# Eight layers on one core: gathers, one copy and one limit are moved in three of them

### What does this kernel compute?

```python
# every line of the model: x = x + layer(_layernorm(x), ...); B, S, D = 16, 256, 256; the context has 77 tokens
def bit_linear(x, w):                                   # L0_ffn, 256 -> 1024 -> 256
    scale = 127.0 / clip(max(abs(x), axis=-1), 1e-05)
    xq = clip(round(x * scale), -128, 127) / scale      # wq: w rounded to -1, 0, 1 times its mean size
    return einsum('bsd,hd->bsh', xq, wq)
h = bit_linear(x, w1); h = depthwise_conv1d(h, conv_w, conv_b)
h = silu(h); y = bit_linear(h, w2)

# L1_ffn: two of eight experts per token; its weighted rows are added to x
routed = einsum('eth,te->th', expert_out, coef)

# L2_xattn: 16 heads of 16, masked
scores = where(mask == 1, -inf, einsum('bhqd,bhkd->bhqk', qh, kh) * scale)
attn = softmax(scores, axis=-1)
out = einsum('bhqk,bhkd->bhqd', attn, vh)

def fp4_quant_dequant(x):                               # L2_ffn, 256 -> 704 -> 256
    xb = x.reshape(shape[:-1] + (shape[-1] // 16, 16))
    scale = maximum(max(abs(xb), axis=-1, keepdims=True) / 6.0, 1e-12)
    xn = xb / scale
    idx = searchsorted([0.25, 0.75, 1.25, 1.75, 2.5, 3.5, 5.0], abs(xn))
    return ([0.0, 0.5, 1.0, 1.5, 2.0, 3.0, 4.0, 6.0][idx] * sign(xn) * scale).reshape(shape)
h = silu(fp4_linear(x, w_gate)) * fp4_linear(x, w_up)
y = fp4_linear(h, w_down)                               # both operands quantised
```

### What does the change do?

In L2, gather 0 of batch b+3 moves from behind the first scaling to ahead of the norm's power, gathers 1 and 2 from behind the masked keys and the second scaling to right behind the power, and gather 3 from behind the repeated tokens to right behind the first scaling. In L0f, ScalarE makes the high part of batch b+1 ahead of the normalised tiles of batch b+2. In L2f, max(|t|, c) is made by ScalarE as relu(|t| - c) + c, in two more passes that use the tensor's own source as scratch, and VectorE's pass goes. Not shown in the diff: `edge` is filled by two memsets with c and -c, waits on `pads` go from 4 to 6, and every call of `size` gets `edge`.

```diff
@@ -757,14 +757,14 @@
                             keep_back(b - 2, 1)
                     if k == 2 and exists(e):
                         magic_off(e, 0)
-                    if k == 2 and exists(b + 2):
-                        norm.act_xn(a, b + 2, p, lambda a: a.wait_ge(norm.turned, upto(b, 1)))
                     if k == 2 and exists(f):
                         a.wait_ge(norm.turned, upto(f, 1))
                         if second(f):
                             a.wait_ge(h_banked, upto(e, J))
                         a.activation(xt[0][:, q, :, :], c.ps[:, F_BANK, :].rearrange("p (k s) -> p k s", k=KC),
                                      ACT.Copy).then_inc(xt_hi_done, 1)
+                    if k == 2 and exists(b + 2):
+                        norm.act_xn(a, b + 2, p, lambda a: a.wait_ge(norm.turned, upto(b, 1)))
                     if k == 3 and exists(e):
                         round_h(e, q, 1)
@@ -1441,24 +1441,23 @@
                 f, q, g = b + 1, 1 - p, b + 2
                 if exists(b):
                     scale(b, p, 3)
+                if combines:
+                    gather(b + 3, 0)
                 if exists(g):
                     norm.pool_rstd(g_, g, p)
+                if combines:
+                    gather(b + 3, 1)
+                    gather(b + 3, 2)
                 if exists(f):
                     scale(f, q, 0)
                 if combines:
-                    gather(b + 3, 0)
+                    gather(b + 3, 3)
                 if exists(g):
                     diag(g, p)
-                if combines:
-                    gather(b + 3, 1)
                 if exists(f):
                     scale(f, q, 1)
-                if combines:
-                    gather(b + 3, 2)
                 if exists(g):
                     repeat(g, p)
-                if combines:
-                    gather(b + 3, 3)
                 if exists(f):
                     scale(f, q, 2)
@@ -2346,21 +2345,22 @@
         g.wait_ge(self.head_steps, self.value(3, 3))
         g.tensor_tensor(self.t, self.src, self.wide(self.rs), ALU.mult).then_inc(self.divided, 1)
 
-    def size(self, a):
+    def size(self, a, edge):
+
         a.wait_ge(self.divided, self.value(1, 1))
         a.activation(self.m, self.t, ACT.Abs, scale=2.0 ** 22).then_inc(self.sized, 1)
-
-    def magic(self, v):
-        v.wait_ge(self.sized, self.value(1, 1))
-        v.tensor_scalar(self.m, self.m, 1.5 * 2.0 ** 22, None, ALU.max).then_inc(self.tail_steps, 1)
+        a.wait_ge(self.sized, self.value(3, 1))
+        a.activation(self.src, self.m, ACT.Relu, bias=edge[:, 1:2]).then_inc(self.sized, 1)
+        a.wait_ge(self.sized, self.value(3, 2))
+        a.activation(self.m, self.src, ACT.Identity, bias=edge[:, 0:1]).then_inc(self.sized, 1)
 
     def round(self, v):
-        v.wait_ge(self.tail_steps, self.value(2, 1))
+        v.wait_ge(self.sized, self.value(3, 3))
         v.scalar_tensor_tensor(self.t, self.t, 1.0 - 2.0 ** -24, self.m, ALU.mult, ALU.add).then_inc(self.tail_steps, 1)
 
     def finish(self, g, out, held):
 
-        g.wait_ge(self.tail_steps, self.value(2, 2))
+        g.wait_ge(self.tail_steps, self.value(1, 1))
         g.tensor_tensor(self.t, self.t, self.m, ALU.subtract).then_inc(self.off, 1)
         g.wait_ge(self.off, self.value(1, 1))
         held()
@@ -2403,6 +2403,7 @@
         sil = sb("sil", [P, U, HID])
         h = sb("h", [P, U, HID])
         h_am, h_sc, h_rs = sb("h_am", [P, U, NG]), sb("h_sc", [P, U, NG]), sb("h_rs", [P, U, NG])
+        edge = sb("edge", [P, 2])
...
@@ -2574,8 +2577,6 @@
                     elif new.per == 1:
                         v.wait_ge(norm.xn_done, upto(new.b, TB))
                     new.amax(v)
-                if old is not None:
-                    old.magic(v)
                 if new is not None:
                     if new.per == U:
...
@@ -2669,20 +2670,20 @@
             def step(b, p):
                 e, f = b - 1, b + 2
                 if isinstance(b, int) and b == 0:
-                    w_item(5).size(a)
+                    w_item(5).size(a, edge)
                 if exists(e):
-                    h_item(e, 1).size(a)
+                    h_item(e, 1).size(a, edge)
                 if exists(b):
                     silu(b, 0)
                 if exists(f):
-                    x_item(f, p).size(a)
+                    x_item(f, p).size(a, edge)
                 if exists(b + 1):
                     x_high(b + 1, 1 - p)
                 if exists(e):
                     keep_h(e, 0)
                 if exists(b):
                     silu(b, 1)
-                    h_item(b, 0).size(a)
+                    h_item(b, 0).size(a, edge)
                 if isinstance(b, int) and b == 0:
                     for i in range(GU_LOADS, GU_LOADS + DN_LOADS):
                         w_high(i)
@@ -2691,25 +2692,26 @@
                 if exists(e):
                     keep_h(e, 1)
...
```

More of the change, by code:

```diff
@@ L2462, in _ @@
         def _(pe):
-            pe.wait_ge(pads, 4)
+            pe.wait_ge(pads, 6)
             def turn_w(i):
@@ L2552, in _ @@
             v.memset(hq[:, :, HID:W], 0.0).then_inc(pads, 1)
+            v.memset(edge[:, 0:1], 1.5 * 2.0 ** 22).then_inc(pads, 1)
+            v.memset(edge[:, 1:2], -1.5 * 2.0 ** 22).then_inc(pads, 1)
             def w_low(i):
@@ L2616, in _ @@
             v.wait_ge(*c.loaded[name])
-            v.wait_ge(pads, 4)
+            v.wait_ge(pads, 6)
             slot(w[0], None)
@@ L2692, in step @@
                     keep_h(e, 1)
-            w_item(0).size(a)
+            a.wait_ge(pads, 6)
+            w_item(0).size(a, edge)
             xn(0, 0)
-            w_item(1).size(a)
-            x_item(0, 0).size(a)
+            w_item(1).size(a, edge)
+            x_item(0, 0).size(a, edge)
             w_high(0)
             w_high(1)
-            w_item(2).size(a)
+            w_item(2).size(a, edge)
             w_high(2)
@@ L2703, in _ @@
             xn(1, 1)
-            w_item(3).size(a)
+            w_item(3).size(a, edge)
             x_high(0, 0)
@@ L2708, in _ @@
             xn(2, 0)
-            x_item(1, 1).size(a)
+            x_item(1, 1).size(a, edge)
             w_high(6)
             w_high(7)
-            w_item(4).size(a)
+            w_item(4).size(a, edge)
             batches(a, step, 0, 2, ahead=3)
@@ L2750, in step @@
                     finish_h(b, 0)
-            g.wait_ge(pads, 4)
+            g.wait_ge(pads, 6)
             w_item(0).divide(g)
```

### What did one profiled run look like?

One profiled execution on the slowest core, in us unless ns is written; L12 is line 12 of the kernel. 1 busy time (PEld: TensorE's weight loads), 2 busy tenths in 40 slices (PEclk: granted clock), 3 DMA queues, 4 the chain that ended last, 5 costly groups with the idle time before them and its releaser, 6 DMA issues. The chain is left out here.

```text
span 2120.9 us, 41454 instructions
## 1 busy us (share of the span) xinstructions
PE 1752.9 (83%) x12330; PEld 1465.3 (69%) x12330; DVE 1618.8 (76%) x3871; ACT 1162.0 (55%) x2944; POOL 931.8 (44%) x1129
## 2 busy tenths in 40 slices
PE   6998466666999879899678888379998799979998
PEld 4776465655666679799455555279998566659998
DVE  3554898985999868654588788788986799978776
ACT  3332588894776645366355445334443577656555
POOL 1000100002666647400476676599996466642221
PEclk7999699997999979999799999789999999999999
DMA  6000980002000012255200010000000100000000
GB/s 189 1 0 0 376 313 0 0 0 75 1 0 0 1 58 73 90 180 160 81 28 25 28 30 20 21 1 0 0 0 1 40 2 0 0 0 16 20 20 25
DMA packets 90092, 99.41 MB, mean 47 GB/s; under 512 B 6193, under 2 KB 85125, under 8 KB 89989
## 3 DMA queue, kind: packets, MB, share of 16 engines
q1 hardware_dynamic: 83845, 81.38, 11.8%
q0 software_dynamic: 6144, 16.79, 2.5%
HBM read 39.95 MB, written 58.20 MB: 46 GB/s over the span
## 5 line engine op out<-in xcount | busy, mean ns | idle before, releaser
L1427 POOL TENSOR_TENSOR L_prob<-L_raw,L_inv 128x512 f32<-128x512 f32 x192 | 202.0, 1052 | 213.2 <-DVE L_inv L1198 186.8
L1329 ACT ACTIVATE L_pt<-ps 128x512 f32<-128x512 f32 x192 | 114.7, 598 | 137.3 <-PE ps L1029 134.1
L1181 DVE TENSOR_REDUCE L_neg_max<-ps 128x8 f32<-128x616 f32 x192 | 151.9, 791 | 31.4 <-PE ps L1013 30.1
L1306 ACT ACTIVATE L_raw<-ps,L_neg_max 128x77 f32<-128x77 f32 x384 | 118.6, 337 | 74.3 <-DVE L_neg_max L1181 74.0
L2288 ACT ACTIVATE L3f_act<-ps,expert_b 128x256 f32<-128x256 f32 x256 | 107.3, 470 | 84.3 <-PE ps L84 84.3
L84 PE MATMUL ps<-L3f_xt_hi,L3f_w_hi 128*128 128x256 f32 x512 | 149.1, 291 | 0.0
L84 PE MATMUL ps<-L3f_xt_lo,L3f_w_hi 128*128 128x256 f32 x512 | 145.2, 284 | 0.0
L84 PE MATMUL ps<-L3f_xt_hi,L3f_w_lo 128*128 128x256 f32 x512 | 145.1, 283 | 0.0
L1029 PE MATMUL ps<-ident,L_prob 128*128 128x128 f32 x768 | 128.4, 291 | 3.9 <-ACT L_pt L1332 2.5
L1438 POOL DMA_INDIRECT w_ffn<-slots,slot_at x64 | 63.8, 997 | 143.6 <-POOLq L135 132.9
L1187 DVE TENSOR_TENSOR L_raw<-ps,L_neg_max 128x616 f32<-128x616 f32 x144 | 115.1, 799 | 7.3
(11 more groups left out here) (397 smaller groups left out, 6440.8 us busy)
## 6 DMA issues: line engine op xcount, KB each, us to landing
slots<-zero_rows SPq DMA_DIRECT2D x6, 5760.0 KB, 35.8
w_ffn<-slots SPq DMA_DIRECT2D x39, 256.0 KB, 2.7
slots<-w_ffn SPq DMA_DIRECT2D x39, 256.0 KB, 2.2
out_x<-x_resid SPq DMA_DIRECT2D x16, 256.0 KB, 2.1
x_resid<-in_x SPq DMA_DIRECT2D x1, 3072.0 KB, 21.6
w_ffn<-in_w_t SPq DMA_DIRECT2D x2, 1024.0 KB, 6.9
w_ffn<-in_expert_w SPq DMA_DIRECT2D x2, 1024.0 KB, 6.5
ctx_t<-in_ctx_t SPq DMA_DIRECT2D x1, 1232.0 KB, 5.5
```

Of the source, the lines that this page charges most:

```text
L1181: v.tensor_reduce(nm, sc, X_AXIS, ALU.max, negate=True).then_inc(maxed, 1)
L1306: last = a.activation(raw[:, n, h * S2:(h + 1) * S2], c.ps[:, bank, col:col + S2], ACT.Exp, bias=neg_max[:, p, n, h:h + 1], accum_out=tota ...
L1329: a.activation(pt[:, m, :, t * P:(t + 1) * P], c.ps[:, PT_BANK + n % 2, :].rearrange("p (i s) -> p i s", i=NP), ACT.Copy).then_inc(pt_done, 1)
L1427: g_.tensor_tensor(prob[:, n, 0:HC * C64].rearrange("p (h s) -> p h s", s=C64), src[:, :, 0:C64], by.broadcast_to([P, HC, C64]), ALU.mult)
```

### How fast was the old version?

| what | value |
| --- | --- |
| time, median of 3 runs | 2123.26 us (2122.05 to 2131.18) |
| the profiled execution's own time, and its span | 2122.66 us, 2120.9 us |
| busy: PE, VectorE (DVE), ScalarE (ACT), GpSimd (POOL) | 83%, 76%, 55%, 44% |
| one gather on GpSimd (L1438), mean | 997 ns, x64 |
| one batch of L2f, from one h division to the same of the next batch | 1478.22 to 1493.87 us |
| L2f, 1420 to 1580 us: VectorE's lower limit (L2355) on h, on x, mean | 586 ns x21, 915 ns x11 |
| L2f, 1420 to 1580 us: GpSimd's subtraction on h, scaling back of h | 1526 ns x21, 1396 ns x22 |
| L0f: high parts (L766), first and last start | 231.3 and 457.9 us, x16 |

### What was predicted before the run?

VectorE was taken to pace the second attention, ScalarE to be busiest in the one-bit feed-forward, GpSimd otherwise full in fp4. Gains of 19 + 12 + 6 = 37 us gave 2086 us, between 2069 and 2108.

### What happened to the run time?

Faster: a run takes 2.3% less time than it did.

The kernel with the change takes 2077.47 us (2074.66 to 2077.59), the one before 2123.44 us beside it: the ratio is 0.9773, with a 95% interval of 0.9748 to 0.9798. The profiled execution took 2077.49 us, its span is 2075.8 us.

A forecast was written before the change was run, and what follows sets the result against it.

The forecast's parts named there:

- The attention: Second attention: VectorE's wait for the last gather goes, net 1.1 to 1.4 us per batch over about 15 batches, 19 us.
- mis-sized term: Second attention: net 1.1 to 1.4 us per batch, from VectorE's 1.46 us wait before the combine less 0.2 to 0.4 us.
- GpSimd's second gap: Second attention, GpSimd's 2.15 us idle before the scaling: two gathers fill it and a little more, put at 0.2 to 0.4 us.
- The reason given: Second attention: the last gather goes out right behind the first scaling, long before the combine, so VectorE's 1.46 us wait goes.
- The one-bit feed-forward: High part ahead of the normalised tiles: VectorE's 1.00 us and ScalarE's 0.87 us waits; about 0.8 us off 15 batches, 12 us.
- The fp4 stage: VectorE loses three passes per batch; only GpSimd's waits for reciprocals can be won, taken as 0.4 us per batch, 6 us.
- the way to a slower end that was named: ScalarE's longer chain delays rounding, 1 to 2 us per batch; two gathers give attention's gain back; 2136 us, chance of slower 0.03.

### Why was the prediction right?

The main cause of the gain is in the second attention: three of its four gathers left the stretch of GpSimd's work that decides when a batch can begin, and the batch went from 18.9 to 16.9 us. That part alone took the kernel from 2122.1 to 2095.6 us, 26.6 us, where the whole change gave 46.0.

**The total.** 2086 us were forecast, 2077.5 us measured: inside the range of 2069 to 2108, 8.5 us faster than the likeliest. The forecast gain was 37 us, the measured one 46 us. The three parts came out as 19, 12 and 6 us in the forecast and as 26.6, 9.9 and 5.4 us when each was run alone. The ratios of the parts alone multiply to 0.9816, while the whole measured 0.9773. With the intervals of the three parts the product may lie between about 0.978 and 0.985, which touches the whole's 0.9748 to 0.9798, and the spans of the three profiles add up to 42.4 us gained (29.7, 11.1 and 1.6) against 45.1: that the parts help each other is not shown.

**The attention: right place, mis-sized term, and a reason that was only half right.** The forecast was that VectorE's wait for the last gather goes, and it went. The size that failed was 1.1 to 1.4 us a batch: 2.0 us were measured. One row with 1.46 us of waiting was taken for the batch, while the wait was about 1.4 and 2.4 us in turn, 17.3 us over nine batches, 1.9 each. And 0.2 to 0.4 us were taken off because two gathers overfill GpSimd's second gap. They do, by 0.27 us (the reciprocal ended at 1168.69 us, the scaling started at 1168.96), but VectorE, the fullest engine after, did not wait for it.

The reason given was that the last gather would go out long before the combine. The runs show something else. With that gather put last in the step, later in order than it was before, the kernel still took 2099.1 us. With all four gathers together right behind the first scaling, so that the last went out 8 us ahead of the combine, it took 2140.6 us. What counts is a loop through three units: from the combine through statistics and VectorE's work behind them to the first scaling; then all that GpSimd puts through until the batch's last gather is out; then its landing, and the next combine. The legs, from one batch of each trace, in us:

| kernel | combine to first scaling | first scaling to last gather | last gather to combine | sum |
| --- | --- | --- | --- | --- |
| before | 6.40 | 9.58 | 2.94 | 18.92 |
| one gather alone moved ahead of the power | 7.15 | 7.72 | 2.87 | 17.74 |
| three in the gaps, the last gather last in the step | 7.13 | 7.20 | 2.89 | 17.22 |
| the change | 7.26 | 1.53 | 8.07 | 16.86 |
| all four behind the first scaling | 6.91 | 5.42 | 7.90 | 20.23 |

The sum is the batch whatever limits it, since each leg starts where the last one ends. That the loop is the limit is seen in its legs. In the first three kernels VectorE waits for no other engine between the combine and the reciprocal that the first scaling needs, GpSimd is full from the first scaling to the last gather, and the combine waits until the landing, 2.9 us behind the issue. In the last two it does not wait for the landing: the last gather is out 8 us ahead of it, so something else is the limit.

GpSimd's gap ahead of the power lies in the first leg and is waiting for VectorE: a gather put there adds no time of its own to the first leg, and it is gone from the second. With one gather alone moved there, the batch fell to 17.8 us and the kernel to 2107.9 us, with the masked keys and the second scaling left behind their gathers. With the change the last one is out 1.53 us behind the first scaling, and VectorE's work, busy 93% of the stage, is taken to set the batch at 16.9 us. With all four together the second leg is short as well (5.42 us), and with a landing of 2.9 us this loop would allow a batch of about 15.2 us; but the masked keys come behind the gathers, PE waits 3.0 us a batch for them, VectorE waits for PE, and the batch is 20.1 us in the mean of twelve. So there are two conditions, an early last gather and keys that are not pushed back, and the change meets both.

The first leg is not fixed. It grew from 6.40 to 7.1 to 7.3 us wherever gathers went into the gaps, and most of that is the combine, which took 2.02 us in the batch before and takes 2.4 to 2.8 us in those kernels; the two gathers that overfill the second gap add 0.27 us.

The landing stayed at about 2.9 us in all three orders in which the combine waited for it. The Trainium skill, DMA: Bandwidth & Descriptors, in the section Anatomy of one DMA — SWDGE (gpsimd) path, puts a transfer at about 2.0 us fixed plus its bytes at 436 GB/s; for a gather of 128 rows of 1 KB that is an estimate of 2.3 us. The trace of before has a median of 2.8 us from issue to landing, half a microsecond above it.

**The one-bit feed-forward.** Right as forecast. The high part went ahead of the normalised tiles, VectorE's wait for it fell from 12.0 to 2.6 us and ScalarE's wait for the hidden scale from 12.6 to 1.5 us (both from 270 to 440 us). Alone it measured 9.9 us, against 12 forecast. ScalarE was called the busiest engine of the stage; VectorE was as busy (228.3 us against 226.5, of the 272.4 from the stage's first statistics to the next stage's), which changes nothing in the sum. After, ScalarE is busy 226 of 260 us, so little of that kind is left.

**The fp4 stage.** Right, and as small as forecast: 5.4 us alone. VectorE shed three passes and was idle instead, 23.3 us in 160 behind ScalarE's longer chain. That did little harm: GpSimd, busy 143.7 of 151 us, waited for a rounded tensor once in 160 us, 0.8 us. Its waiting for reciprocals, 6.1 us in ten batches, went down to 1.4 us, and the batch fell from 15.4 to 15.1 us (the 15.7 us of the forecast was one batch; two in turn take 15.7 and 15.2 us). That nothing else was to be won, since GpSimd is full, was argued and not tested: PE is as full after, 99%. Of the way to a slower end that was named, rounding held up by ScalarE shows in the wait of VectorE, but hardly reached GpSimd; and the two gathers ahead of the scaling delayed it by 0.27 us and gave nothing of the attention's gain back.

### What carries over to other kernels?

When a wait for a DMA recurs once per batch, follow it all the way round before sizing it: from the landing through the work that it releases back to the instruction that issues the next transfer. The loop is the limit when every leg is full or is a wait that the one before it ends; that the legs add up to the batch proves nothing. Then an instruction taken out of a full leg and put into a gap elsewhere shortens the loop, until another engine's work or another loop is longer. Reordering within the full leg can bring the transfer forward as well, but what it pushes back may be what another engine waits for: here the batch went from 18.9 to 20.1 us by it. Measure the other legs again, since the order can stretch them too. And take the size of a wait from the group over many batches, not from one row of the timeline.

### What did the runs show of the hardware?

**The same VectorE instructions take longer beside GpSimd.** The combine's four instructions took 1.66 us at 1025.19 and 1040.97 us before, with GpSimd idle, and 2.53 us in most batches after, where GpSimd's scaling runs beside them. One of the four takes the brunt: their median after is 0.48 us, the longest 1.28 us. The timeline of GpSimd after, beside the combine at 1161.70 us:

```profile
1161.87 1.18 POOL L1427 TENSOR_TENSOR L_prob<-L_raw,L_inv 128x512 f32<-128x512 f32 x1 [1.56 <-DVE L_inv L1198]
1163.01 0.54 POOL L1429 TENSOR_TENSOR L_prob<-L_raw,L_inv 128x104 f32<-128x104 f32 x1
```

GpSimd's own are stretched too (1.18 and 0.54 us, where a scaling with VectorE elsewhere took 1.06 and 0.37). In the batches before, behind the wait, the combine had mostly taken 2.1 to 2.2 us. So about 0.4 us of the gain are given back per batch, beside work that the change brought closer together. The Trainium skill, SBUF — State Buffer, in the section Who interferes with whom, says that a VectorE instruction with two SBUF inputs contends with a GpSimd instruction that reads SBUF; the combine has two such inputs, and so far as 1.66 us alone and 2.53 us beside GpSimd go, the trace agrees. That the port is the cause was not tested by a run.

**The granted clock followed the batch.** Over the attention's stretch TensorE was granted 0.95 of its full clock before (1078 to 1305 us) and 1.00 after (1060 to 1260 us), and 0.87 (1080 to 1250 us) with all four gathers behind the first scaling, where PE waits 3 us a batch for keys. At 1.00 it stays at its upper level of 2.4 GHz throughout; below that it spent part of the stretch at the lower one. No leg of the loop holds a matmul that was waited for, so this is taken for a companion of the shorter batch rather than its cause; but VectorE's shorter wait for scores (8.3 us in 180 to 4.9 us in 155) may owe a part to it, and that was not separated.
